# Two banks in turn for three experts, and another order of steps, in a two-layer attention and mixture kernel

**Trace summary.** The page is one execution under the profiler, slowest core; times in us unless marked ns, Lnnn a source line. Parts: engine busy times, 40 slices in busy tenths (PEclk is TensorE's granted clock), DMA queues, the critical chain, the costliest instruction groups (busy, mean ns, idle before and its releaser), DMA issues.

```text
span 575.5 us, 8816 instructions; the slowest of 8 cores (573.0 to 575.5 us)
## 1 busy us (share of the span) xinstructions
PE 546.5 (95%) x3202; PEld 347.6 (60%) x3202; DVE 383.8 (67%) x688; ACT 333.4 (58%) x506; POOL 270.3 (47%) x223
## 2 busy tenths in 40 slices
PE   8899999999999999899998999999999998999997
PEld 7544556545654565344545445457667787888886
DVE  5767757887578557858576775884743356856455
ACT  4457655666476546545465656757466656655653
POOL 3167564757274546455232012505333455566664
PEclk9999999999999999899999999999999999999999
DMA  7047052002000000000000000000000000000000
GB/s 182 6 124 208 2 155 85 0 1 74 1 2 1 0 1 1 1 1 1 1 2 0 2 1 0 2 1 0 1 1 2 1 1 1 0 19 2 0 1 25
DMA packets 11473, 13.05 MB, mean 23 GB/s; under 512 B 1408, under 2 KB 8992, under 8 KB 11424
## 3 DMA queue, kind: packets, MB, share of 16 engines
q1 hardware_dynamic: 11424, 12.41, 7.7%
HBM read 11.86 MB, written 0.55 MB: 22 GB/s over the span
## 4 chain that ended last, share of the span: by engine, by line
PE 65%; DVE 18%; ACT 7%; issue 6%; POOL 3%; DMA 0%; SPq 0%; DVEq 0%; POOLq 0%; ACTq 0%
PE ring L1447 37%; PE O L1447 15%; PE Y L1447 9%; DVE nm L1282 3%; DVE nm L1155 3%; PE Y L1561 1%; DVE th L1358 1%; ACT th L1037 1%; DVE st L1117 1%; POOL hs L859 1%; ACT nrm L907 1%; DVE acc L1417 1%; POOL rstd L790 1%; ACT Pt L999 1%; DVE qk L1149 1%
## 5 line engine op out<-in xcount | busy, mean ns | idle before, releaser
L859 POOL TENSOR_TENSOR hs<-hs,th 128x512 f32<-128x512 f32 x63 | 93.3, 1482 | 96.1 <-DVE th L1358 96.1
L1447 PE MATMUL O<-Pt,V 128*64 128x512 f32 (+1 forms) x512 | 98.7, 610 | 0.0
L936 ACT ACTIVATE Pt<-ring 128x1024 f32<-128x1024 f32 x64 | 65.4, 1022 | 56.1 <-PE ring L1447 54.7
L1358 DVE SCALAR_TENSOR_TENSOR th<-th,ring 128x512 f32<-128x512 f32 x64 | 43.9, 687 | 74.9 <-ACT th L1037 74.5
L1447 PE MATMUL ring<-hT,w 128*128 128x512 f32 (+1 forms) x336 | 92.5, 410 | 0.7 <-ACT V L918 0.5
L1155 DVE TENSOR_REDUCE nm<-ring 128x2 f32<-128x1024 f32 x64 | 75.8, 1222 | 21.2 <-PE ring L1447 21.1
L804 POOL TENSOR_TENSOR PS<-PS,Pt 128x1024 f32<-128x1024 f32 x32 | 76.9, 2404 | 26.7 <-ACT Pt L936 24.9
L1447 PE MATMUL ring<-qk 64*128 64x512 f32 x512 | 83.5, 424 | 5.8 <-DVE nm L1155 4.0
L1282 DVE TENSOR_REDUCE nm<-ring 128x2 f32<-128x1024 f32 x64 | 76.0, 1221 | 19.4 <-PE ring L1447 19.1
L999 ACT ACTIVATE Pt<-ring 128x1024 f32<-128x1024 f32 x64 | 65.2, 1023 | 35.8 <-PE ring L1447 35.6
L1034 ACT ACTIVATE hs<-ring 128x512 f32<-128x512 f32 x63 | 37.5, 596 | 62.7 <-PE ring L1447 62.6
(11 more groups left out here) (208 smaller groups left out, 760.6 us busy)
## 6 DMA issues: line engine op xcount, KB each, us to landing
wgu<-wgu SPq DMA_DIRECT2D x8, 512.0 KB, 7.5
wd<-wd SPq DMA_DIRECT2D x8, 256.0 KB, 8.6
biasd<-tabx SPq DMA_DIRECT2D x1, 2048.0 KB, 10.6
xin<-x SPq DMA_DIRECT2D x4, 256.0 KB, 2.8
Pt<-wqkv SPq DMA_DIRECT2D x3, 256.0 KB, 5.0
out<-acc SPq DMA_DIRECT2D x4, 128.0 KB, 2.0
Pt<-wmod SPq DMA_DIRECT2D x2, 128.0 KB, 4.5
Pt<-wmod SPq DMA_DIRECT2D x1, 256.0 KB, 5.8
```

What stands on the lines that cost most here:

```text
L859: pool.tensor_tensor(hs[:, turn(ph, n), :], hs[:, turn(ph, n), :], th[:, n % 2, :], ALU.mult).then_inc(hs_up.sem, 1)
L936: act.activation(Pt[:, jc, :, :], unit(ph, "sc0", p, jc)[:, :, :], EXP, scale=SCALE0).then_inc(p0_up.sem, 1)
L1358: dve.scalar_tensor_tensor(th[:, n % 2, :], th[:, n % 2, :], 1.0, unit(ph, "gu", n)[:, 0, :], ALU.add, ALU.mult).then_inc(gs_up.sem, 1)
L1447: return pe.matmul(o, lhsT, rhs, start=start, stop=stop, **k)
```

**Old kernel.**

| what | before |
|---|---|
| time, median of 3 | 578.14 us (578.1 to 578.39) |
| profiled execution | 577.28 us |
| its span, slowest core | 575.5 us |
| TensorE matmul busy | 546.5 us (95%) |
| VectorE busy | 383.8 us (67%) |
| ScalarE busy | 333.4 us (58%) |
| GpSimd busy | 270.3 us (47%) |
| TensorE busy in 460 to 480 us | 18.12 of 20 us |
| TensorE busy in 480 to 500 us | 18.29 of 20 us |
| TensorE busy in 500 to 560 us | 60.00 of 60 us |

**Reference program.**

```
h = layernorm(x) * (1 + ca) + sa
x = x + ga * attention(h)
h = layernorm(x) * (1 + cb) + sb
x = x + gb * ffn(h)            # both layers have this form

# ffn of layer 1 (E = 8 experts, H = 128, F = 512)
g = einsum('bsh,ehf->ebsf', x, w_gate)
u = einsum('bsh,ehf->ebsf', x, w_up)
h = silu(g) * u
expert_out = einsum('ebsf,efh->ebsh', h, w_down)
cw = router_probs * gate_weights, normalised over the experts
out = einsum('ebsh,bse->bsh', expert_out, cw)
```

**Modification.** The hidden chunks `hs` get four buffers in place of three. In the first own batch, the down products of experts 5 and 7 go to bank O and those of expert 6 to Y, where before only expert 7 went to O; the waits for a free bank follow. The turned rows of the last batch (`ht 3`) stand between `gu 30` and `down 28` of the first batch; before, they stood ahead of `gu 30`. The last batch's mixture takes two `gu` and then two `down` at a time, in place of one and one. At the start, the first three maxima stand next to each other, the products of the modulation columns (`init 6`) behind the transposed maxima.

```diff
--- before.py
+++ after.py
@@ -34,7 +34,7 @@
 E1, FF = 8, 512
 FC = FF // P
 TEMP = 0.1
-NH = 3
+NH = 4
 NU = 3
 NF = E1 * FC
 WARM, WARM_VE, WARM_RSTD, WARM_HT = 16, 6, 4, 4
@@ -141,10 +141,11 @@
                 steps.append(mixture.pop(0))
 
     for s in (("load",), ("init", 0), ("ln", 0), ("init", 1), ("lnb", 0), ("init", 5), ("ht", 0), ("scb",),
-              ("init", 7), ("proj0", 0), ("v0", 0), ("max0", 0, 0), ("init", 6), ("max0", 0, 1), ("v0", 1),
-              ("max0", 0, 2), ("max0", 0, 3), ("proj0", 1), ("init", 2)):
+              ("init", 7), ("proj0", 0), ("v0", 0), ("max0", 0, 0), ("max0", 0, 1), ("max0", 0, 2),
+              ("v0", 1), ("max0", 0, 3), ("proj0", 1), ("init", 2)):
         add(0, *s)
     add(0, "mt0", 0)
+    add(0, "init", 6)
     for k in range(total):
         for p in range(PAIRS):
             if k < last:
@@ -230,15 +231,18 @@
             add(groups[n + 2][0], "proj1", groups[n + 2][1])
     for s in (("pv1", G - 1, NC - 1), ("d1", G - 1), ("nat", G - 1), ("post1",), ("ln", 3), ("norm1", 0), ("norm1", 1), ("gain1",),
               ("ln", 4), ("lnb", 4, 0), ("lnb", 4, 1), ("ht", 3), ("route",)):
-        add(last, *s)
+        if s != ("ht", 3):
+            add(last, *s)
         mix()
+        if s == ("ht", 3):
+            steps.insert(len(steps) - 1, (last, s))
 
     rest, then = mixture[-2:], mixture_steps(last, True)
     steps += mixture[:-2] + [then[0], rest[0], then[1], rest[1]] + then[2:]
     return steps
 
 
-def mixture_steps(k, ends=False):
+def mixture_steps(k, twos=False):
 
     steps = []
     for n in range(NF + 2):
@@ -246,9 +250,13 @@
             steps.append((k, ("gu", n)))
         if n >= 2:
             steps.append((k, ("down", n - 2)))
-    if ends:
-        i = steps.index((k, ("gu", NF - 1)))
-        steps[i - 1:i + 1] = steps[i], steps[i - 1]
+    if twos:
+        steps = []
+        for n in range(0, NF + 2, 2):
+            if n < NF:
+                steps += [(k, ("gu", n)), (k, ("gu", n + 1))]
+            if n:
+                steps += [(k, ("down", n - 2)), (k, ("down", n - 1))]
     return steps
 
 
@@ -656,7 +664,7 @@
 
         def products(ph, e):
 
-            return O[:, :].rearrange("p (c d) -> p c d", c=NC) if e % 2 and (ph.last or e == E1 - 1) else Y
+            return O[:, :].rearrange("p (c d) -> p c d", c=NC) if e % 2 and (ph.last or e >= E1 - 3) else Y
 
         def turn(ph, n):
 
@@ -1769,10 +1777,10 @@
                     sig, m = freed_by(prev)
                     pe.wait_ge(sig.sem, sig.at(ph.path, k, m))
 
-                if fc == 0 and ph.first and e == E1 - 1:
+                if fc == 0 and ph.first and e == E1 - 3:
                     pe.wait_ge(ot1_up.sem, ot1_up.at(ph.path, ph.path.last, 2 * G - 2))
                 elif fc == 0:
-                    pe.wait_ge(acc_up.sem, acc_up.at(ph.path, f, e - 2 if ph.last and e < E1 - 1 else e - 1))
+                    pe.wait_ge(acc_up.sem, acc_up.at(ph.path, f, e - 2 if ph.last and e < E1 - 1 or ph.first and e >= E1 - 2 else e - 1))
                 w = wd[:, e, fc, :]
                 if ph.last and e >= E1 - 2:
                     pe.wait_ge(s_fold, e - E1 + 3)
```

**Effect.** Slower: a run takes 0.53% more time than it did.

The changed kernel takes 581.10 us (median of 6 runs, 579.73 to 581.46) against 578.26 us before (median of 6). The ratio is 1.0053, with a 95% interval of 1.0042 to 1.0063: it is slower by 0.5%, about 3 us. In some executions, whatever the kernel, the cores of one die show a lower granted clock and the time is some per cent longer (633.72 us once in the six of before); the ratios leave these out.

The account below looks back on a forecast made before the run. It took the last 180 us as bound by TensorE with few waits left. Terms of 1.6 us (0.74 + 0.4 + 0 + 0.5), 0.3 and 0.3 make about 2.2 us off 578.14: 575.9 us, range 574.6 to 578.2.

Parts of the forecast that it names:

- the router: Last batch's turned rows: their 0.85 us wait moves to router's products, behind ScalarE's chunk 30 work; booked 0, perhaps some lost.
- The two banks: First own batch, experts 5 and 6: bank waits of 0.74 and 1.06 us go; 0.74 + 0.4 us booked.
- The wait before the last down product of the first batch: First batch: the 0.67 us wait ends as chunks 30 and 31 come earlier on VectorE; 0.5 us booked.
- The pairs: Last batch's mixture: two gate-and-up groups back to back save 1.8 us at most, down products return most; 0.3 us booked.
- The start: Kernel start: four maxima close up and moved small products fill the wait for their copy; 0.3 us booked.
- The other side: Chunk 30 on ScalarE holds router and first gate-and-up 2 us more, pairs wait for split weights: 579.5 us; slower 0.09.

**Why the prediction was wrong.**

**The main cause.** The last batch's turned rows, moved behind the gate-and-up products of chunk 30, cost more than all else gained. With this step alone put back the changed kernel took 577.49 us in place of 581.10; with this step alone added, the kernel before took 582.16 us in place of 578.45. The cost has two parts. The first is the delay itself, 1.44 us without any fall of the clock: from the last transposes of layer 1 to the last down products it took 108.61 us with TensorE's wait filled by products that are no part of the result, and 107.17 with the step in its old place. The router's products alone start 1.9 us later (29.78 us behind the last transposes against 27.84), and half a microsecond comes back behind them, where the wait before the first batch's last down product goes. The second part is TensorE's clock. Behind the wait of 1.79 us before the router's products the granted clock fell to 0.50; with the wait filled it stayed at 1.00 and the time fell from 581.10 to 578.84 us. From the router's products to the last down products this part is 1.57 us on five cores and 3.14 us on three.

**The step that failed: the router.** The prediction saw the wait move. ScalarE would serve chunk 30 before it read the turned rows, so the wait would move from the rows to the router's products, and this was booked as 0, "perhaps some lost". The wait did move and grew from 0.85 to 1.79 us, although ScalarE's work for chunk 30 took 1.6 us and not the 1.8 that was reckoned. Its order on ScalarE is the cause of the longer wait: with the rows served first there, the wait was 0.73 us. That alone did not save the time, which was 579.85 us, as the clock fell there too. The term 0 should have been a loss of 1.9 us at the router, 1.44 us net of what comes back, and the prediction had no term at all for the clock, which added at least 1.57 us. That the clock can fall in this kernel was in the profile before: its mean was 0.83 from 240 to 260 us on the slowest core.

Added up from the stages, the start gained 0.63 us, the last batch's mixture 0.14, the delay cost 1.44 and the clock 1.57 or 3.14: 2.2 us more on five cores and 3.8 on three. The measured medians differ by 2.84 us.

**The two banks: 0.74 + 0.4 us booked, nothing found.** Both waits for the bank did go. With the two banks alone the kernel took 578.17 us against 578.45, a ratio of 0.9995 (0.9984 to 1.0006), and the turned rows came 25.09 us behind the last transposes of layer 1, where they came 25.07 us before. Their place is set by a chain of norm, gain and second norm on VectorE, GpSimd and ScalarE, which stood still: ScalarE's second half of the last norm began 24.05 us behind the same transposes before and 24.08 with the two banks. TensorE only waited elsewhere: 0.89 and 0.81 us for split weights, and 0.85 us for the norm. The prediction cut the second wait for such a reason but counted the first in full; the chain swallows both.

**The wait before the last down product of the first batch: 0.5 us booked.** It was 0.67 us before and is gone after, but not for the reason given, that chunks 30 and 31 come earlier on VectorE. Chunk 31 came 1.0 us later there (34.72 us behind the last transposes of layer 1 against 33.69). TensorE itself got to that down product later still, at 38.40 us against 35.78. With the turned rows in their old place the wait is there again, 0.66 us.

**The pairs: 0.3 us booked, about 0.14 found.** A pair took 4.58 us, as two rounds of one and one had (4.57). With the turned rows back, the way from the router's products to the end was 79.34 us against 79.48 before. As forecast, the down products in a row gave back what the gate-and-up groups saved: 1.70 us for two in place of 1.62, and 2.88 in place of 2.96. That these 0.14 us are the pairs' is argued, since the fourth buffer and they were not run apart.

**The start: 0.3 us booked, 0.63 found.** From the first transposed rows to the first selector products the kernel took 13.64 us in place of 14.27, within 0.03 on every core and in every kernel that had this part. The small products of the modulation columns now stand where TensorE had waited 0.97 us for the copy of the maxima.

**The other side.** The way to slower that the prediction named, 2 us more before the router and the first gate-and-up, ends in 579.5 us. The place and the size of the delay were about right (1.9 us at the router). It had no term for the clock and stayed 1.6 us short; its second half, pairs that wait for split weights, shows as one wait of 0.36 us and no loss over the whole mixture.

**What to carry to other kernels.**

A wait that is moved to another product is not removed: follow its releaser through the in-order queue of the engine that serves it, and count what now stands ahead there. Where a bank's wait goes, ask what holds the same engine next; if the next mark stays where it was, the wait only had company. And a wait on TensorE in a thin stretch may cost twice, once as idle time and once as a lower clock behind it; a few idle products in it are a cheap test of that, and here gave back 2.3 us.

**What the runs showed of the hardware.**

The loss to the clock comes in steps. From the router's products to the start of the very last down products, the cores of the changed kernel took 80.38 to 80.39 us or 81.96 to 81.97 us and nothing between, one and two steps of 1.57 us above the 78.82 us at full clock. On the three cores with two steps the router's products themselves already ran slowly (1.44 to 1.53 us, against 1.04 on the slowest core). A similar pattern stands between the first selector products and layer 1's last transposes: 437.1, 438.6 or 439.8 us, with a mean clock of 1.00, 0.83 or about 0.67 from 240 to 250 us. Cores of the kernel before, of the changed one and of the one with the late rows alone show all three. Which core gets which step differs from core to core within one execution, and the slowest core sets the time.

How close the kernel stands to such a fall was not expected either. With waits of 0.89, 0.80, 0.85 and 0.66 us between 474 and 500 us the clock stayed at 1.00 from 490 to 502 us; with waits of 0.73 and 0.57 us behind one of 0.89 it fell to half. Nor does the busy time of a few microseconds tell it: in the kernel with the late rows alone TensorE was busy for 2.67 of the 4 us from 478 and the clock stayed at 1.00 behind them, while with ScalarE serving the rows first it was busy for 2.86 of the 4 us from 490 and the clock fell. What exactly decides it stays open.
